# Inverse-transform loads in shared matrix buffers, and 64-row projections with two heads per row half in the recurrence

**Profiler page.** How to read it: one execution, slowest core, us unless ns; L and a number is a source line. 1 busy time by engine, 2 the same in 40 slices (tenths; PEclk the granted TensorE clock), 3 DMA queues, 4 the chain that set the end, 5 groups by cost and what they waited for, 6 DMA issues and landing times. The chain is left out here.

```text
span 5177.3 us, 105483 instructions
## 1 busy us (share of the span) xinstructions
PE 3840.4 (74%) x39792; PEld 2379.8 (46%) x39792; DVE 3073.8 (59%) x7767; ACT 1629.3 (31%) x2710; POOL 1138.4 (22%) x1736
## 2 busy tenths in 40 slices
PE   7883777878675397777777878787777861999991
PEld 5873665768565243443435353444435341333330
DVE  2268769585984017665665757666656663555554
ACT  2232323232223003233232323233242321555550
POOL 2000001000100012324132232414141332434341
PEclk8886676767666698888888979888888975999995
DMA  3110010101000220000000000000000001222224
GB/s 149 48 13 2 7 15 3 18 4 19 2 5 9 63 96 16 13 5 13 2 12 5 6 12 5 13 5 13 5 12 2 9 11 41 86 86 82 83 80 135
DMA packets 223650, 156.17 MB, mean 30 GB/s; under 512 B 168688, under 2 KB 190079, under 8 KB 222248
## 3 DMA queue, kind: packets, MB, share of 16 engines
q1 hardware_dynamic: 199020, 114.14, 8.4%
q0 software_dynamic: 20736, 27.45, 1.7%
q10 hardware_dynamic: 3456, 8.39, 0.4%
HBM read 102.74 MB, written 47.70 MB: 29 GB/s over the span
## 5 line engine op out<-in xcount | busy, mean ns | idle before, releaser
L2250 DVE TENSOR_TENSOR moe_hid<-moe_act,moe_ps 114x512 f32<-114x512 f32 x432 | 296.9, 687 | 335.5 <-ACT moe_act L2166 324.3
L1575 ACT ACTIVATE attn_probs<-attn_ps 128x1024 f32<-128x1024 f32 x320 | 299.9, 939 | 502.4 <-PE attn_ps L1306 500.2
L1306 PE MATMUL attn_ps<-attn_q2BD,attn_qk 64*128 64x512 f32 (+1 forms) x1280 | 343.4, 612 | 128.8 <-DVE attn_mx L1821 82.6
L660 POOL MEMSET orth_A<- 32x48 f32 (+1 forms) x800 | 104.5, 131 | 1442.0 <-PE orth_ps L511 1408.9
L2106 PE MATMUL moe_ps<-moe_xT,moe_W 64*114 64x512 f32 x1728 | 413.9, 610 | 1.4 <-ACT moe_xT L2155 1.4
L1293 PE MATMUL attn_ps<-attn_BD,attn_qk 64*128 64x512 f32 (+1 forms) x1280 | 357.8, 649 | 29.5 <-DVE attn_BD L1809 18.5
L2268 POOL DMA_INDIRECT returned<-moe_y,moe_reply x288 | 276.2, 959 | 456.2 <-DVE moe_y L2239 359.2
L1220 POOL TENSOR_TENSOR attn_probs<-attn_probs,attn_K 128x512 f32<-128x512 f32 x128 | 170.7, 1347 | 897.6 <-ACT attn_probs L1575 897.4
L1206 POOL DMA_INDIRECT sent<-attn_parcel,attn_place_i x288 | 287.3, 998 | 135.9 <-issue 83.7
L2166 ACT ACTIVATE moe_act<-moe_ps 114x512 f32<-114x512 f32 x432 | 258.1, 597 | 143.3 <-PE moe_ps L2106 135.1
L1181 POOL TENSOR_TENSOR attn_rstd<-attn_st,attn_minus_half 128x8 f32<-128x8 f32 x86 | 149.1, 1734 | 577.0 <-DVE attn_st L1667 576.2
(11 more groups left out here) (290 smaller groups left out, 7731.6 us busy)
## 6 DMA issues: line engine op xcount, KB each, us to landing
moe_W<-w SPq DMA_DIRECT2D x72, 342.0 KB
moe_W<-w SPq DMA_DIRECT2D x72, 171.0 KB
moe_x<-sent SPq DMA_DIRECT2D x72, 130.0 KB
sum_got<-returned SPq DMA_DIRECT2D x16, 512.0 KB, 3.3
dft_tab<-dft SPq DMA_DIRECT2D x1, 4640.0 KB, 21.0
spectrum<-dft_spec SPq DMA_DIRECT2D x5, 928.0 KB, 3.6
orth_E<-spectrum SPq DMA_DIRECT2D x20, 232.0 KB
idft_zf<-filtered SPq DMA_DIRECT2D x1, 4640.0 KB
```

The source lines that it names most:

```text
L1306: last = pe.matmul(pair_banks("score", n)[:, r, late * 2 * P:4 * P], tile_of(q, 1, j)[half], q2BD[half, (TILES2 * q + t) % 2, late:2, :, : ...
L1575: act.activation(probs[:, u % RP, :, late:2].rearrange("p b i h t -> p b (i h t)"), pair_banks("score", u)[:, :, late * 2 * P:4 * P], ACT.Exp,
L2250: dve.tensor_tensor(hid[:, j % 2, c, :], act1[:, c % 3, :], ps[0:EHC, 2 * (c % 3) + 1, :], ALU.mult).then_inc(S["hid_done"], 1)
```

**Old kernel.**

- median of three runs: 5197.46 us (5194.74 to 5202.04)
- profiled execution, its own time: 5179.07 us
- span in the profile: 5177.3 us
- TensorE busy: 3840.4 us (74%)
- VectorE busy: 3073.8 us (59%)
- ScalarE busy: 1629.3 us (31%)
- mean granted TensorE clock: 0.814 of full

**Computes.**

```python
...
        zfft = W @ xfft                                  # per frequency, W from a solve
        z = jnp.fft.irfft2(zfft, norm='ortho')
        z = z[:, :, PAD:-PAD, PAD:-PAD] + bias[:, None, None]
...
        def linear_recurrence(x, rq_w, rq_b, rk_w, rk_b, rv_w, rv_b, ro_w, ro_b):
            fmap = lambda z: jax.nn.elu(z) + 1.0
            Q = fmap((x @ rq_w + rq_b).reshape(B, T, NUM_HEADS, D_HEAD))
            K = fmap((x @ rk_w + rk_b).reshape(B, T, NUM_HEADS, D_HEAD))
            V = (x @ rv_w + rv_b).reshape(B, T, NUM_HEADS, D_HEAD)
            S = jnp.cumsum(jnp.einsum('bthd,bthm->bthdm', K, V), axis=1)
            Z = jnp.cumsum(K, axis=1)
            out = jnp.einsum('bthd,bthdm->bthm', Q, S)
            denom = jnp.einsum('bthd,bthd->bth', Q, Z)[..., None] + EPS_REC
            return (out / denom).reshape(B, T, D) @ ro_w + ro_b
...
    x = x + _L0_conv_ref(_gn(x), ...)                    # 16 images, 64 channels, 32 x 32
    t = _to_tokens(x)
    t = t + _L1_attn_ref(_ln_t(t), ...)                  # 16 sequences of 1024 tokens, 4 heads of 16
    t = t + _L1_ffn_ref(_ln_t(t), ...)                   # top 2 of 8 experts
```

**Patch.** The two halves of `A` become separate tiles that outlive the filter. The odd half, free after group 3, takes the inverse transform's spectrum, tables and pixels; four of five spectrum groups and two tables are loaded while the filter still works on group 4. Two of the last four matrix builds are moved one slot earlier, one of them into a third buffer in that half. The even half holds attention's weights, constants and cleared tiles, loaded and cleared during the inverse transform, which is unrolled; the first tokens are kept in SBUF. The projections take 64 rows of weights and of tokens each. The recurrence makes its products for two chunks together, two heads in each row half.

```diff
+    last = NGRP - 1
+    if s == SLOT_LAST - 1:
+        yield "make", 0, ("H", last, 0)
+        yield "make", 2, ("H", last, 1)
+        return
+    if s == SLOT_LAST:
+        yield "make", 1, ("H", last, 2)
+        yield "use", 0, ("H", last, 0)
+        yield "make", 0, ("H", last, 3)
+        for c in range(1, CL):
+            yield "use", (0, 2, 1, 0)[c], ("H", last, c)
+        return
     chunks = chunk_order(s)
...
-                    yield s, (kind, g, c, n), "dve" if n % 2 else "act"
+                    yield s, (kind, g, c, n), "dve" if n % 2 and s != SLOT_LAST - 1 else "act"
...
+                        if (g, c) == (NGRP - 2, CL - 1):
+                            for n in range(2):
+                                sp.wait_ge(z_sent[n], 64 * (zn + 1))
+                            sp.dma_start(late["tab"][:, 0], idft[0]).then_inc(early_in, 16)
+                            for k in range(NGRP - 1):
+                                sp.dma_start(late["zf"][:, k], filtered[k].rearrange("f (c n) -> f c n", c=2)
+                                             ).then_inc(early_in, 16)
+                            sp.dma_start(late["tab"][:, 1], idft[1]).then_inc(early_in, 16)
...
+def late_buffers(half):
+    flat = half[:].rearrange("q f n -> q (f n)")
+    xt_at, tab_at = NGRP * 2 * BC, NGRP * 2 * BC + FI * NW - 2 * BC
+    return {"zf": flat[0:FG, 0:NGRP * 2 * BC].rearrange("f (g c n) -> f g c n", g=NGRP, c=2),
+            "chunk": flat[:, 4 * 2 * BC:4 * 2 * BC + FI * NW],
+            "xt": flat[:, xt_at:xt_at + 2 * BC].rearrange("p (j n) -> p j n", j=2),
+            "tab": flat[0:FG, tab_at:tab_at + 4 * NGRP * P].rearrange("f (j m n) -> f j m n", j=2, n=P)}
+def attention_buffers(half):
+    flat = half[:].rearrange("q f n -> q (f n)")
+    out, at = {}, 0
+    for name, shape in (("W", [PACK_N]), ("PB", [BIAS_N]), ("F2", [HID // P, C]), ("R", [ROWS_N]), ("K", [MASKS_N]),
+                        ("t", [2, PT, C]), ("BD", [2, PT, HEADS, P]), ("v", [2, PT * VW + VN]), ("rv", [2, PT * VW + VN]),
+                        ("negm", [4, P]), ("mx", [PT, TILES2, 2, 2, 2])):
+        size = math.prod(shape)
+        view = flat[:, at:at + size]
+        if len(shape) > 1:
+            names = "abcde"[:len(shape)]
+            view = view.rearrange(f"p ({' '.join(names)}) -> p {' '.join(names)}", **dict(zip(names, shape)))
+        out[name] = view
+        at += size
+    assert at <= FG * NW
+    return out
...
-            sp.dma_start(bias_b[:], bias.partition_broadcast(P)).then_inc(once_in, 16)
-            sp.dma_start(zf[:], filtered.rearrange("g f (c n) -> f g c n", c=2)).then_inc(once_in, 16)
-            sp.sem_inc(added, 4)
-            with sp.Fori(0, PAIRS) as i:
-                for j in range(2):
-                    sp.wait_ge(added, 4 * i + 2 * j + 2)
-                    sp.dma_start(tab[:, j], idft[2 * i + j]).then_inc(tile_in[j], 16)
-                    sp.dma_start(xt[:, j], base[bass.ts(2 * i + j, P), :]).then_inc(tile_in[j], 16)
+            sp.dma_start(zf[:, NGRP - 1], filtered[NGRP - 1].rearrange("f (c n) -> f c n", c=2)).then_inc(zf_in, 16)
+            sp.dma_start(bias_b[:], bias.partition_broadcast(P)).then_inc(bias_in, 16)
+            for i in range(PT):
+                j = i % 2
+                if i >= 2:
+                    sp.wait_ge(added, 2 * i - 2)
+                    sp.dma_start(tab[:, j], idft[i]).then_inc(tab_in[j], 16)
+                sp.dma_start(xt[:, j], base[i * P:(i + 1) * P, :]).then_inc(xt_in[j], 16)
+                if i == 3:
+                    sp.dma_start(ahead["W"], packed).then_inc(weights_in, 16)
+                    sp.dma_start(ahead["PB"], biases).then_inc(weights_in, 16)
+                    sp.dma_start(ahead["F2"], f2).then_inc(weights_in, 16)
+                if i == 4:
+                    sp.dma_start(ahead["R"], rows.partition_broadcast(P)).then_inc(weights_in, 16)
+                    sp.dma_start(ahead["K"], masks).then_inc(weights_in, 16)
+            sp.wait_ge(weights_in, 16 * 5)
 
         @block.tensor
         def _(pe):
-            pe.wait_ge(once_in, 32)
-            with pe.Fori(0, PAIRS) as i:
-                for j in range(2):
-                    pe.wait_ge(tile_in[j], 32 * i + 32)
-                    pe.wait_ge(added, 4 * i + 2 * j + 2)
-                    for half in range(2):
-                        for n in range(NGRP * 2):
-                            last = pe.matmul(ps[:, 2 * j + half, :], tab[:, j, n, :],
-                                             zf[:, n // 2, n % 2, half * BANK:(half + 1) * BANK],
-                                             start=n == 0, stop=n == NGRP * 2 - 1)
-                        last.then_inc(conv, 1)
+            pe.wait_ge(early_in, 16 * (NGRP + 1))
+            for i in range(PT):
+                j = i % 2
+                if i >= 2:
+                    pe.wait_ge(tab_in[j], 16 * (i // 2))
+                    pe.wait_ge(added, 2 * i - 2)
+                for half in range(2):
+                    for n in range(NGRP * 2):
+                        if i == 0 and half == 0 and n == 2 * NGRP - 2:
+                            pe.wait_ge(zf_in, 16)
+                        last = pe.matmul(ps[:, 2 * j + half, :], tab[:, j, n, :],
+                                         zf[:, n // 2, n % 2, half * BANK:(half + 1) * BANK],
+                                         start=n == 0, stop=n == NGRP * 2 - 1)
+                    last.then_inc(conv, 1)
 
...
+            for name in ("BD", "v", "rv", "negm"):
+                dve.memset(ahead[name], 0.0).then_inc(blank, 1)
+            dve.memset(ahead["mx"], -HUGE).then_inc(blank, 1)
...
+                act.activation(ahead["t"][:, :, i, :], tok[:, j, 0:2 * C].rearrange("p (q c) -> p q c", q=2),
+                               ACT.Copy).then_inc(kept, 1)
...
+            pool.memset(minus_half[:], -0.5).then_inc(G["ones_set"], 1)
+            pool.wait_ge(G["ones_set"], 1)
             power(0)
+            for a in (q2BD, x, kept, taken_e, live):
+                pool.memset(a[:], 0.0).then_inc(G["ones_set"], 1)
+            pool.tensor_copy(parcel[:, :, :, :, C], K[:, MASKS["reply"]].rearrange("p (q c i) -> p q c i", q=2,
+                                                                                   c=TOPK)).then_inc(G["ones_set"], 1)
+            pool.wait_ge(G["ones_set"], 7)
...
-                pe.matmul(bank(q, n), W[:, w.start + cols.start:w.start + cols.stop],
-                          xT[:, q].rearrange("p a t -> p (a t)"), start=True, stop=True).then_inc(SQ[q][sem], 1)
+                half = slice(C * r, C * r + C)
+                pe.matmul(bank(q, n), W[half, w.start + cols.start:w.start + cols.stop],
+                          xT[half, q].rearrange("p a t -> p (a t)"), start=True, stop=True).then_inc(SQ[q][sem], 1)
...
-                for c in range(PT + 2):
+                for m in range(PAIRS + 1):
                     for q, S in both:
-                        if c == 0:
+                        if m == PAIRS:
+                            continue
+                        if m == 0:
                             pe.wait_ge(S["q_spread"], HEADS * b + HEADS)
-                        if c < PT:
-                            if c >= 2:
-                                pe.wait_ge(S["ia_ready"], PT * b + c - 1)
-                            pe.matmul(bank(q, c % 2), tile_of(q, 1, c), BD[:, q, c].rearrange("p h t -> p (h t)"),
-                                      start=True, stop=True).then_inc(S["ia_ps"], 1)
-                        if c < 2:
+                        else:
+                            pe.wait_ge(S["ia_ready"], PAIRS * b + m)
+                        for c in (2 * m, 2 * m + 1):
+                            for r in range(2):
+                                half = slice(2 * HP * r, 2 * HP * (r + 1))
+                                last = pe.matmul(bank(q, r)[:, c % 2 * 2 * P:(c % 2 + 1) * 2 * P], tile_of(q, 1, c)[half],
+                                                 BD[half, q, c, 2 * r:2 * r + 2, :].rearrange("p h t -> p (h t)"),
+                                                 start=True, stop=True)
+                        last.then_inc(S["ia_ps"], 1)
+                    for q, S in both:
+                        if m == 0:
                             continue
-                        d = c - 2
-                        if d == 0:
+                        pe.wait_ge(S["ia_ready"], PAIRS * b + m)
+                        if m == 1:
                             pe.wait_ge(S["state_ready"], b + 1)
-                        if d >= 2:
-                            pe.wait_ge(S["r_ready"], PT * b + d - 1)
-                        dst = out_heads(bank(q, 2 + d % 2))
-                        pe.wait_ge(S["ia_ready"], PT * b + d + 1)
-                        for h_ in range(HEADS):
-                            at = d * VW + h_ * (DH + 1)
```

(118 more changed lines are left out.)

66 lines of the change are left out of this document (29 added, 37 removed).

**Forecast.** Stages run one after another, so ending a wait on one stage's path ends it for the program. Savings of 67 + 9 + 14 + 64 = 154 us take 5197 to about 5043 us, range 4980 to 5100.

**Effect.** The edit saved 3.2% of the run time.

The changed kernel takes 5034.78 us (median of four runs, 5014.74 to 5044.15) where the kernel before takes 5199.75 us beside it. One of the four runs of the kernel before, at 7388.65 us, lies far above the others and is left out of the ratio (the median of the other three is 5197.46 us). The ratio is 0.9681, 95% interval 0.9643 to 0.9718, so it is 3.2% faster, some 165 us.

The account below looks back on a forecast made before the run.

Parts of the forecast that it names:

- The loads of the transform: Between filter and inverse transform: about 80 us are loads started after the filter; 13 us stay, 67 us saved.
- The clearing and constants of attention: Ahead of attention's first variance: clearing and loading go under the transform, 16 us, of which GpSimd's clears may return 2.
- The two matrix builds: Behind the last elimination: two of four last builds, 1.19 + 3.19 us each, move under it, saving 9 us.
- The projections: Attention rounds: 24 half-height products at 0.31 instead of 0.55 us remove 6 us of TensorE, 4 us a round on the path.
- The recurrence: Attention rounds: paired half-height products take about 4 us less TensorE; VectorE then sets the pace, 4 us a round saved.
- The way to end slower: Attention: pairing and denser products lose granted clock, some 150 us, plus stalls; early loads delay the filter; about 5220 us; slower 0.03.

**Why the prediction was right in its time, and where its steps missed.**

The time was forecast at 5043 us and measured at 5034.78 us. That it came so close is partly luck, as terms of the sum missed to either side. The main cause of the gain is what runs ahead of the attention rounds: with that part alone the kernel took 5100.72 us, 99 us of the 165 (88 us by its marks, from the last but one elimination to the first key eviction: 396.9 to 308.6). The second is the projections at half height: with them put back to 128 rows the changed kernel took 5099.74 us, 65 us more, and without the paired recurrence they made 46 us (5100.72 to 5054.20). The paired recurrence has 1 to 19 us by the same four times, the least certain share, since the intervals reach 11 to 19 us to either side.

- **The loads of the transform, forecast at 67 us with 13 us of loading left: right in the sum, not in its parts.** The stretch from the last filter output to the last tile fell by 66.3 us. But of loading only 3.6 us are left, in which TensorE waits for the last spectrum group, so some 70 us of it went (in the kernel before, 73 us lay between the issue of the first load at 1716.8 and the first product at 1790.2); most of the difference came back as clock, since the first ten products took 13.8 us at mostly half clock, where the kernel before needed 11.2 up to its first half tile (1790.22 to 1801.46). With the loads issued after the filter again the stretch was 44.9 us longer, so 45 of the 66 come from loading early. The other 21 must then come from how the stage itself loads and waits (the pixels no longer stand ahead of the first product); that was argued and not tried, nor what share each of those edits has.
- **The clearing and constants of attention, forecast at 16 less 2: right.** Last tile to first variance fell from 20.8 to 5.1 us. From there to the first key eviction 2.2 us came back (15.2 to 17.4): ScalarE's first copy there waits for the end of GpSimd's clears, and the first projections wait 3.2 us for ScalarE.
- **The two matrix builds, forecast at 9 us: the step was mis-sized, and the clock took a part of the gain back.** The sum took 1.19 + 3.19 us for a build; the row it was read from is half of one, as a build's copies come in two such rows. With the loads issued after the filter the move was worth 14.9 us behind the last elimination (67.8 us to 52.9). In the changed kernel 7.6 us remain, and in four other kernels with the same filter 5.4 to 13.5. The low ones are those in which the granted clock stayed at 0.50 for 23 us behind the elimination instead of 11. The constants of those builds also wait in one queue behind 5.0 MB of early loads, and TensorE stands 16.1 us for them, but beneath the elimination; the elimination itself ends 2 to 3 us later for it, as ScalarE is late for its root. The Trainium skill, DMA: Bandwidth & Descriptors, section on queues, rings and completion order, says that each DMA engine consumes a ring's descriptors in order; the trace agrees, as the constants issued at 1604.5 us released TensorE at 1635.2.
- **The projections, forecast at 4 us a round: 5.4 to 5.6 us.** The term that was mis-sized is the cost of a product, forecast at 0.55 us at full height and 0.31 at half. The group's busy time was divided by its count, but each product stands as two records, so 0.55 us was half a product: the feed-forward's eight products took 9.33 us, 1.17 apiece, and 5.51 us at half height, 0.69 apiece. TensorE saved 3.8 us there, not 2, and the path shortened by 3.4. Where ScalarE reads every product twice, ahead of the recurrence, TensorE's saving was 2.9 us and the path gained 1.2. The clock took a part here too: over the feed-forward's eight products the mean granted clock fell from 0.75 to 0.67. The Trainium skill, FP8 and Floating Point Precision, TensorE Precision Notes, says that true FP32 takes four passes through the array; four passes of 512 columns at 2.4 GHz are 853 ns, an estimate from that page, and the transform's ten products in 8.58 us at a granted clock of 1.00 agree.
- **The recurrence, forecast at 4 us a round because VectorE would then set the pace: this step failed.** The loop took 31.66 us before and 31.59 after. TensorE had about a fifth less to do per chunk (1.98 us before; after, 0.50 for the products of keys and queries and 1.12 for those with the values), but its granted clock ate the saving. Before, it was busy nearly from end to end and ran at 1.00 from the loop's first microseconds. After, it has gaps: in six of eight loops the head runs at 0.50 for some 5 us longer, and in all eight the end does, where TensorE idles 1.6 us for VectorE ahead of the last pair, whose products then take 1.96 us instead of 1.10. With the loads issued after the filter, one loop was granted 1.00 from its first microsecond to its end and took 27.8 us where its neighbours took 31.9, so the 4 us are there at the full clock. Moving one variance behind the last masks took the idle time and the half clock out of the loop (28.3 us); the half clock then came in the stretch behind, which grew by 1.5 us, and the kernel gained 9 us, within its uncertainty.
- **The way to end slower, that denser products cost granted clock, was half right**: the mean granted clock of attention fell from 0.85 to 0.82. That took the recurrence's share and some of the projections', and the rounds still became 7.1 us shorter.

So the errors lay on both sides: by the traces the projections made some 12 us more than their 32, and the recurrence at least half of its 32 less. The sum of 154 us was 19 above what the two profiled executions differ by (135) and 11 below the difference of the medians (165), and the drift between executions, up to 15 us in the filter alone, is as large. The range held; the 8 us between forecast and measured time are no measure of how good the steps were.

**What to carry to other kernels.**

Divide a group's busy time by products, not by records, before scaling it. Where a stage starts by waiting for loads whose data has long been final, find it a buffer that an earlier stage has finished with, and see what small loads of the earlier stage will stand behind the big ones in the queue; issuing those first was not tried here. When TensorE gets less work in a loop that another engine paces, expect part of the gain back as clock, and look at the granted clock at the head and the end of the loop. Before comparing two lengths of TensorE's work, compare the clocks that were granted over them.

**What the hardware showed that was not expected.**

A stretch of identical instructions took 27.8 or 31.9 us in the same execution, with the granted clock at 2.4 GHz from its first microsecond on, or at 1.2 GHz for its first 5 and last 6 us. Eight 512-column products at half height, in alternating row halves, took 5.51 us where eight at full height had taken 9.33 in the feed-forward, and 5.89 against 8.31 behind the first transposition of a round, which looks like 1.4 to 1.7 times as fast; but length times granted clock is 7.0 to 7.1 us in each of the 24 groups of eight before and 3.67 in each of the 24 after, so at the same clock they are 1.9 times as fast. And 5.0 MB of loads queued beneath a compute stage kept a small transfer of that stage under way for 31 us (issued at 1604.5, its reader released at 1635.2), though the DMA engines were a quarter busy; TensorE stood 16.1 us of it.
